# A Mamba and expert pipeline: the next batch prepared inside the running round, one operand of many VectorE operations in PSUM

## The edit

- The whole preparation of batch b+1, `entry` included, is now `prep`, spread over steps 0 to 14 of round b. u, zg and delta have two buffers, as have the B and C rows in DRAM. Only du is made later, by `input_scale`, one half at a time.
- The taps read the input projection where TensorE left it, in PSUM, instead of from a padded copy in SBUF; the tanh values and the softplus terms also stay in PSUM. The convolution moves from steps 17 to 27 to steps 7 to 10.
- The routing keeps copies or results of several operands in PSUM bank 5 (`s_ps`, `masked_ps`, `c_eq` and others), so that one operand of most of its operations is there. The comparisons go one token tile at a time.
- The routing stands at steps 3 to 16, the experts at steps 14 to 31 (two steps take two of them). An expert's first operation on VectorE goes between the two scans of a step, its second behind them.
- The scan pipeline runs on over the round's end. The sum over states on VectorE takes steps 14, 15 and 26 to 31 (before: 12 to 15 and 28 to 31).
- The hardware loops over rounds are written out, on all engines.

```diff
-SUMMED = 12
+ON_VECTOR = (14, 15) + tuple(range(26, KSTEP))
...
+    u = sb("u", [P, 2, DC, S])
+    zg = sb("zg", [P, 2, DC, S])
+    delta = sb("delta", [P, 2, DC, S])
...
+    c_eq = ps[:, 5, 0:E * E]
+    s_ps = ps[:, 5, 256:256 + 4 * E]
+    masked_ps = ps[:, 5, 400:400 + 4 * E]
...
+    PREP_END = 15
+    TURN_AT = 16
+    moe_at = [14 + (9 * j) // 10 for j in range(MOE)] + [KSTEP, KSTEP + 1]
+    paired = [j for j in range(MOE) if moe_at[j + 1] == moe_at[j]]
...
 # GpSimd
-            with pool.Fori(0, B) as b:
-                rnd(b)
+            input_part(0, 0)
+            for r in range(B):
                 for k in range(KSTEP):
                     if k + 1 < KSTEP:
-                        input_part(b, k + 1)
-                    output_part(b, k)
+                        input_part(r, k + 1)
+                    elif r + 1 < B:
+                        input_part(r + 1, 0)
+                    output_part(r, k)
...
 # VectorE
-            def conv(n, pair, j):
...
-                    last = V.scalar_tensor_tensor(u_raw[:, c, :], xpad[:, c, tap:tap + S], taps[:, c, tap:tap + 1],
-                                                  u_raw[:, c, :], ALU.mult, ALU.add)
...
+                def conv(c):
                     for j in range(1, TAPS):
...
+                        V.scalar_tensor_tensor(u[:, q, c, j:S], ps[:, 6 + c % 2, 0:S - j], taps[:, c, tap:tap + 1],
+                                               u[:, q, c, j:S], ALU.mult, ALU.add).then_inc(prep_vector.sem, 1)
...
+                if k == 7:
+                    conv(0)
+                if k == 8:
+                    conv(1)
+                    u_gate(0)
+                if k == 9:
+                    u_gate(1)
+                    z_gate(0)
+                    conv(2)
+                if k == 10:
+                    u_gate(2)
+                    z_gate(1)
+                    conv(3)
...
+                if k == 13:
+                    for c in (2, 3, 0, 1):
+                        after_tensor(f"dt{c}")
+                        V.tensor_scalar(delta[:, q, c, :], ps[:, 4 + c, :], b_dt[:, c:c + 1], 0.0, ALU.add, ALU.max).then_inc(prep_vector.sem, 1)
...
-                        step(V.tensor_tensor(ce, other, own, ALU.is_equal), f"ceq{h}")
-                        step(V.tensor_tensor(ce, ce, before, ALU.mult), f"ceql{h}")
...
+                        step(V.tensor_tensor(ce, other, own, ALU.is_equal), f"ceq{t}")
+                        step(V.tensor_tensor(ce, ce, lower[:], ALU.mult), f"ceql{t}")
...
-            with dve.Fori(1, B - 1) as b:
-                rnd(b, True, True)
...
+            for r in range(B):
+                for k in range(KSTEP):
+                    scan(r, k, 0)
+                    early = [j for j in range(MOE) if r and j not in paired and moe_at[j] + 1 == k]
+                    for j in early:
+                        expert_act(r - 1, j)
...
+                    scan(r, k, 1)
+                    for j in early:
+                        expert_weigh(r - 1, j)
...
+                    if r + 1 < B:
+                        prep(r + 1, k)
+                    if r:
+                        route(r - 1, k)
```

More of the change, by code:

```diff
@@ L209, in mamba_and_experts @@
-    scan_scalar = Steps(sem("scan_scalar"), [f"dA{k}_{i}" for k in range(KSTEP) for i in range(2)])
[L210 to L215, removed]
+    prep_tensor = Steps(sem("prep_tensor"), ["tok_lo", "tok", "mean", "var", "inv", "x0", "x1", "z0", "x2", "x3", "z1", "z2",
+                                             "xd", "z3", "dt2", "dt3", "dt0", "dt1"])
@@ new lines, in mamba_and_experts @@
+    du_vector = Steps(sem("du_vector"), ["du0", "du1"])
+    scan_scalar = Steps(sem("scan_scalar"), [f"dA{k}_{i}" for k in range(KSTEP) for i in range(2)])
+    scan_vector = Steps(sem("scan_vector"), [f"scan{k}_{i}" for k in range(KSTEP) for i in range(2)])
+    input_pool = Steps(sem("input_pool"), [f"dBu{k}" for k in range(KSTEP)])
+    output_pool = Steps(sem("output_pool"), [f"hC{k}" for k in range(KSTEP)])
+    sum_tensor = Steps(sem("sum_tensor"), [f"Y{k}" for k in range(KSTEP) if k not in ON_VECTOR])
@@ L230, in mamba_and_experts, with wait_summed @@
     TOK_LOADS, LOADS, EXPERT_LOADS = 16 * 5, 16 * 11, 16 * 4
[L231 to L239, removed]
+    PREP_END = 15
+    TURN_AT = 16
+    moe_at = [14 + (9 * j) // 10 for j in range(MOE)] + [KSTEP, KSTEP + 1]
+    paired = [j for j in range(MOE) if moe_at[j + 1] == moe_at[j]]
+    def wait_summed(eng, r, k):
+        steps = sum_vector if k in ON_VECTOR else sum_tensor
+        eng.wait_ge(steps.sem, steps.at(r, f"Y{k}"))
     with nc.Block() as block:
@@ L246, in load_x @@
             def load_x(b, hi):
[L248 to L254, removed]
+                if hi and b:
+                    sp.wait_ge(prep_tensor.sem, prep_tensor.at(b, "tok_lo"))
+                elif b:
+                    sp.wait_ge(prep_tensor.sem, prep_tensor.at(b - 1, "tok"))
+                dst = x_first_hi if hi and b == 0 else x_in[:]
+                sp.dma_start(dst, a["x"][b][:, hi * half:(hi + 1) * half, :]).then_inc(x_loaded[hi], 16)
             for dst, src in (
@@ L294, in rnd @@
[L294 to L310, removed]
@@ L312, in _ @@
-            load_x(1, 0)
-            rnd(0, True, True)
-            with sp.Fori(1, B - 2) as b:
-                rnd(b, True, True)
[L316 to L320, removed]
+                sp.dma_start(c_row[:, k % 2, :], bc_dram[r % 2, row:row + 1, :].to_broadcast([P, S])).then_inc(c_loaded[k % 2], 16)
@@ new lines, in _ @@
+            store_rows(0)
+            for r in range(B):
+                for k in range(KSTEP):
+                    load_b(r, k)
+                    if k:
+                        load_c(r, k - 1)
+                    elif r:
+                        load_c(r - 1, KSTEP - 1)
+                    if k == 4 and r + 1 < B:
+                        load_x(r + 1, 1)
+                    if k == 8 and r + 2 < B:
+                        load_x(r + 2, 0)
+                    if k == 8 and r + 2 == B:
+                        sp.wait_ge(prep_tensor.sem, prep_tensor.at(B - 1, "tok"))
+                        for dst, name in ((qkv_w, "qkv_w"), (o_w, "o_w")):
+                            sp.dma_start(dst, a[name].rearrange("(c p) o -> p c o", p=P)).then_inc(proj_loaded, 16)
+                    if k == 17 and r + 1 < B:
+                        store_rows(r + 1)
@@ L416, in scan_step, with decay @@
[L416 removed]
+            def decay(r, k):
                 half, n = divmod(k, NS)
[L418 to L421 removed]
                 for i in range(2):
+                    if k % NS == 0 and i == 0:
+                        act.wait_ge(prep_vector.sem, prep_vector.at(r, f"delta{half}"))
                     if k:
[L424 removed]
+                        act.wait_ge(scan_vector.sem, scan_vector.at(r, f"scan{k - 1}_{i}"))
+                    elif r:
+                        act.wait_ge(scan_vector.sem, scan_vector.at(r - 1, f"scan{KSTEP - 1}_{i}"))
@@ L468, in _ @@
             act.wait_ge(setup_vector.sem, setup_vector.at(0, "pad"))
-            for k in range(8, KSTEP):
-                front(0, k)
-            rnd(0, False, True)
-            with act.Fori(1, B - 1) as b:
-                rnd(b, True, True)
-            rnd(B - 1, True, False)
-            for k in range(MOE_AT):
+            for k in range(6, PREP_END):
+                prep(0, k)
+            decay(0, 0)
+            for r in range(B):
+                for k in range(KSTEP):
+                    if k + 1 < KSTEP:
+                        decay(r, k + 1)
+                    elif r + 1 < B:
+                        decay(r + 1, 0)
+                    if r:
+                        route(r - 1, k)
+                    if r + 1 < B:
+                        prep(r + 1, k)
+                    if r:
+                        for j in range(MOE):
+                            if moe_at[j] == k:
+                                expert_step(r - 1, j)
+            for k in range(TURN_AT):
                 route(B - 1, k)
@@ L499, in spread_tokens, with prep, after_scalar, after_vector @@
                 return last
-            def front(n, at):
-                half = XC // 2
-                if at <= 4:
-                    hi = at > 0
-                    first, end = (at - 1, at) if hi else (0, half)
-                    if not first:
-                        pe.wait_ge(x_loaded[hi], n * 16 + 16)
-                    for k in range(first, end):
-                        for o in range(HC):
-                            last = mm(ps[:, 6 + o, :], tok_w[:, hi * half + k, o * P:(o + 1) * P], x_tile(n, hi)[:, k, :],
-                                      not hi and k == 0, hi and k == half - 1)
-                    if end == half:
-                        last.then_inc(front_tensor.sem, 1)
-                if at == 5:
-                    pe.wait_ge(front_scalar.sem, front_scalar.at(n, "h"))
+            def prep(n, k):
```

(201 more changed lines are left out.)

595 lines of the change are left out of this document (258 added, 337 removed).

## The computation

```python
h = einsum('bhid,oi,od->bho', x, weighted_sum, weight)
h = h + mamba(layernorm(h)); h = h + experts(layernorm(h))

def mamba(x):                                    # 512 inner channels, 16 states
    x_in, z = split(x @ W_in, 2)
    u = silu(causal_conv_of_4_taps(x_in) + conv_b)
    dt_lr, Bm, Cm = split(u @ W_xproj, [16, 32])
    delta = softplus(dt_lr @ W_dt + b_dt)
    dA, dBu = exp(delta * A), delta * u * Bm     # for each channel and state
    h_t = dA_t * h_{t-1} + dBu_t                 # scan over the 512 tokens
    y = (sum over states of h * Cm + D_skip * u) * silu(z)
    return y @ W_out

def experts(x):                                  # 16 experts of width 128, 4 shared blocks of 128
    s = sigmoid(x @ gate.T)                      # best 2 of 4 groups, then best 4 experts, by ranks
    combine = 2.5 * s[top 4] / sum(s[top 4])
    return sum_e(combine_e * (silu(x @ up_e) @ down_e)) + silu(x @ shared_up) @ shared_down
```

## Where the time went without the edit

| what | value |
|---|---|
| time, median of 3 runs | 2824.0 us (2821.39 to 2830.84) |
| the profiled execution | 2833.76 us, span 2831.9 us |
| VectorE, TensorE, GpSimd, ScalarE busy in the span | 69%, 81%, 45%, 29% |
| a middle round, 730.2 to 971.5 us: VectorE, TensorE, GpSimd busy | 196.7, 191.8, 152.3 us |
| its first 27.9 us (the entry): VectorE, TensorE, GpSimd busy | 17.7, 26.3, 0.0 us |
| the last round, 1695.2 to 1905.0 us: VectorE, TensorE, GpSimd busy | 162.6, 154.3, 144.0 us |
| one product of GpSimd (128x1024) | 2.4 us, 64 in a round |

### Profiler output for the unedited kernel

The page is one execution under the profiler, slowest core; times in us unless marked ns, Lnnn a source line. Parts: engine busy times, 40 slices in busy tenths (PEclk is TensorE's granted clock), DMA queues, the critical chain, the costliest instruction groups (busy, mean ns, idle before and its releaser), DMA issues. The chain is left out here.

```text
span 2831.9 us, 19963 instructions
## 1 busy us (share of the span) xinstructions
PE 2306.9 (81%) x5348; PEld 1005.8 (36%) x5348; DVE 1953.4 (69%) x1855; ACT 812.7 (29%) x1138; POOL 1267.4 (45%) x544
## 2 busy tenths in 40 slices
PE   6756878768878877886887786597899999798999
PEld 2312423323333333332334332143344444343443
DVE  2586888697798778769778886974445999753000
ACT  2433423432432243243334224231142000120121
POOL 0795865667476476756647665680000000320000
PEclk8876889899888978998998896697999999999999
DMA  4432321222232132222222222220100000448231
GB/s 159 127 104 75 102 72 57 94 85 78 68 93 74 48 117 74 74 75 89 74 59 91 74 74 75 70 93 0 38 0 0 0 0 0 175 164 318 77 109 52
DMA packets 104291, 227.24 MB, mean 80 GB/s; under 512 B 14416, under 2 KB 25480, under 8 KB 97312
## 3 DMA queue, kind: packets, MB, share of 16 engines
q1 hardware_dynamic: 99376, 200.30, 22.5%
q10 hardware_dynamic: 2304, 16.78, 1.5%
q0 software_dynamic: 2544, 9.44, 0.9%
HBM read 201.83 MB, written 24.64 MB: 80 GB/s over the span
## 5 line engine op out<-in xcount | busy, mean ns | idle before, releaser
L345 POOL TENSOR_TENSOR scan_region<-scan_region,c_row 128x1024 f32<-128x1024 f32 x256 | 611.1, 2387 | 408.9 <-DVE scan_region L740 407.0
L339 POOL TENSOR_TENSOR scan_region<-du,b_row 128x1024 f32<-128x1024 f32 x256 | 624.2, 2440 | 263.3 <-DVE du L733 263.0
L740 DVE TENSOR_TENSOR_SCAN scan_region<-ps,scan_region 128x512 f32<-128x512 f32 x512 | 595.7, 1205 | 78.4 <-POOL scan_region L339 65.8
L426 ACT ACTIVATE ps<-delta,a_neg 128x512 f32<-128x512 f32 x512 | 351.5, 690 | 910.5 <-DVE scan_region L740 908.5
L486 PE MATMUL ps<-scan_region,ident 128*128 128x512 f32 x768 | 439.2, 703 | 134.0 <-POOL scan_region L345 122.0
L486 PE MATMUL ps<-mx,up_w 128*128 128x512 f32 x512 | 268.5, 650 | 92.5 <-DVE m_act L770 92.4
L486 PEld LDWEIGHTS ps<-scan_region,ident 128*128 128x128 f32 x768 | 163.4, 223 | 365.7 <-POOL scan_region L345 171.8
L770 DVE SCALAR_TENSOR_TENSOR m_act<-m_act,ps 128x512 f32<-128x512 f32 x160 | 109.7, 686 | 202.4 <-ACT m_act L446 201.4
L486 PE MATMUL ps<-m_act,down_w 128*128 128x512 f32 x512 | 245.2, 602 | 2.2 <-DVE m_act L775 2.2
L1444 POOL MEMSET base_f<- 128x128 f32 x1 | 0.2, 204 | 523.5 <-POOLq L981 523.5
L486 PEld LDWEIGHTS ps<-mx,up_w 128*128 128x128 f32 x512 | 97.1, 199 | 242.6 <-DVE m_act L770 155.2
(11 more groups left out here) (200 smaller groups left out, 3013.8 us busy)
## 6 DMA issues: line engine op xcount, KB each, us to landing
b_row<-bc_dram SPq DMA_DIRECT2D x256, 256.0 KB, 3.1
c_row<-bc_dram SPq DMA_DIRECT2D x256, 256.0 KB, 3.1
tw<-in_tw_dram SPq DMA_DIRECT2D x16, 1024.0 KB, 11.7
own_w<-mixed ACTq DMA_DIRECT2D x16, 1024.0 KB, 8.0
tw<-own_w SPq DMA_DIRECT2D x16, 1024.0 KB, 7.5
x_in<-in_x_dram SPq DMA_DIRECT2D x15, 1024.0 KB, 5.3
out_dram<-x_in POOLq DMA_DIRECT2D x8, 512.0 KB, 7.5
part_w<-base_part POOLq DMA_DIRECT2D x6, 512.0 KB, 6.8
```

What stands on the lines that cost most here:

```text
L339: nc.gpsimd.tensor_tensor(h[:, k % TILES], du[:, 2 * half:2 * half + 2, :], spread_over(b_row[:, k % 2, :], 2), ALU.mult)\
L345: nc.gpsimd.tensor_tensor(h[:, k % TILES], h[:, k % TILES], spread_over(c_row[:, k % 2, :], 2), ALU.mult)\
L426: A.activation(ps[:, 2 + i, :], delta[:, c, :], ACT.Exp, scale=a_neg[:, c, n:n + 1]).then_inc(scan_scalar.sem, 1)
L740: V.tensor_tensor_scan(v, ps[:, 2 + i, :], v, 0.0, ALU.mult, ALU.add).then_inc(scan_vector.sem, 1)
```

## A guess before measuring

Floors per round were GpSimd's 156 us and TensorE's some 170 us; 241 - 28 + 18 - 37 = 194 us, kept as 195 with in-order queues and three chains. Sum 2824 - 321 = 2503 us; predicted 2505 us, between 2430 and 2595.

## On the chip

Faster: a run takes 5.7% less time than it did.

The kernel after took 2662.65 us (median of 4 runs, 2653.09 to 2674.61), the kernel before 2822.69 us: a ratio of 0.943, with a 95% interval of 0.9385 to 0.9475. It is 160 us faster, where 319 were forecast, and the time lies outside the stated 2430 to 2595 us. The profiled execution of the kernel after is its fastest, 2653.09 us, so a round of it is, by estimate, 1.4 us shorter than in the median run.

What follows compares the result with a forecast made beforehand.

Steps and rivals of the forecast that it cites:

- This term: Routing on VectorE: small operations wait for GpSimd, each losing 2 us; one operand in PSUM saves about 25 us per round.
- the drain: Between batches: GpSimd's 27.9 us idle goes (28 us off the round), while about 18 us of VectorE's work stays.
- Twelve taps: Convolution on VectorE: reading one operand from PSUM saves 1.0 us per tap, 12 us per round.
- The floor of 170 us for TensorE: Per round: TensorE, busy for 192 us at a granted clock near 0.88, needs some 170 us at full clock.
- The first round: Round without routing: saves perhaps 5 us.
- The last round: Round that prepares nothing: saves about 40 us.
- the tail: End of the kernel, where GpSimd is idle: it stays, as do the later layers.
- the six middle rounds: Six full rounds, each kept at 195 us: save 46 us each, 276 us.
- slower rival: Rounds: waits between chains bind every step, 32 steps take 259 us, kernel about 2950 us; slower given 0.03.

## Review

### Why the prediction was half right

**The main cause of the measured gain is the routing with one operand in PSUM.** The kernel before with this part alone took 2673.94 us, ratio 0.9464; the whole change took 2662.65, ratio 0.943. In a round VectorE's small routing operations fell from 45.4 to 17.5 us, and the round from 241.7 to 218.7. The forecast had 25 us per round for this; 23.0 were measured. This term was right, and so, in the main, was the mechanism behind it, an operation that waits while GpSimd works. Not all of it is the operand pair: four operations with a single input in SBUF took 12.1 us of the 45.4 before, and the same four take 4.1 us in the kernel with this part alone, one of them with its input now in PSUM.

**The step that failed is the drain.** The prediction took the 27.9 us between two batches, in which GpSimd did nothing, off the round, and added the 18 us of VectorE in them again: 10 us gained. It had the row with TensorE, busy for 26.3 of these 27.9 us, and left it out of the sum. The row (length, then PE, PEld, DVE, ACT and POOL busy, granted clock, the share of the DMA engines and GB/s), and TensorE's longest work in the drain of the kernel before:

```profile
730.20:758.10 27.90, 26.25 (x57) 10.09 (x56) 17.67 (x18) 14.21 (x14) 0.00 (x1) 0.94 0.15 41
...
735.17 7.13 PE L486 MATMUL ps<-zg,w_out 128*128 128x512 f32 x16 [0.60 <-DVE u L756]
742.24 3.63 PE L486 MATMUL ps<-u,w_x 128*48 128x512 f32 x8
746.64 3.69 PE L486 MATMUL ps<-c_row,w_dt 16*128 16x512 f32 x8 [0.77 <-ACT c_row L405]
750.26 8.83 PE L486 MATMUL ps<-x_in,tok_w 128*128 128x512 f32 x16
```

This work was not removed but moved. The output projection (`w_out`) and the first half of the token projection (`tok_w`) now stand in steps 0 to 3 of the next round, which grew from 17.7 to 35.0 us; there VectorE waits 13.2 us for the routing's mean, which stands behind these projections in TensorE's queue. With six of eight chunks of the token projection left out, some 10 us of TensorE, the round fell by 10.0 us and the kernel to 2597.04 us. So TensorE's time was on the path there. Beside the cheap routing, the drain's removal and the cheap taps, for which the forecast had 10 and 12 us per round, bought 0.2 together: 218.7 us per round with the drain and the old taps, 218.5 with all of the change. No run took the drain out by itself.

**The terms were added as if they were independent.** Twelve taps were to save 12 us in a round. Each did fall from 1698 to about 746 ns, but eight of them left out altogether moved the round by 1.3 us. The routing in PSUM gains 151 us by itself; the other parts gain 80 us with the routing left in SBUF; together they gain 160. As the rows have it, each takes VectorE off a path on which TensorE and the chains of waits stand next: TensorE is busy for 185 of 219 us in a round after, VectorE for 154, GpSimd for 150. The floor of 170 us for TensorE supposed full clock all round; the granted clock was 0.88 in steps 4 to 13, and TensorE reached 185.

**The ends were taken too low and too high.** The first round gained 16 us (188.5 to 172.2), where 5 were forecast: it lost the drain as well, without a routing. The last round gained 16 of the forecast 40, and 10 came from the start and the tail. With 139 us from the six middle rounds, where 276 were forecast, that is the span's 181 us.

**What stays open** is steps 4 to 13. They take 75.5 us after, and 53.8 in the kernel with the cheap routing alone, since the preparation now stands in them: in the last round, which prepares nothing, the same steps take 46.1 us. No single engine was found that sets them. Without six table loads of ScalarE (7.7 us), with TensorE's projections ahead of its sums, or without eight taps (6 us), the round of the trace moved by 0.9 to 1.4 us, and the median of two runs each lay 15 to 25 us below that of the kernel after. The clock blurs these three: steps 4 to 6, the same work in all, took 20.8 us at a granted clock of 0.92 and 23.6 at 0.77, and the lower clock stood there in one of six rounds after, but in three to five of six in these kernels. That 2.8 us is more than any of them moved the round. So they show that none of the three sets the round by itself; what does, a mix of hops between four in-order queues or TensorE's time at the clock it gets, is argued and not shown. Nor was it measured what writing out the hardware loops does. The prediction's slower rival, waits between the chains that bind every step at 81 us for ten steps and give 2950 us, did not come: steps 4 to 13 took 75.5 us, the other 22 together 143.

### What to carry to other kernels

A stretch in which one engine idles need not be free: read there which engine is busy, and count its work, moved, against the gain. When several parts of a change relieve the same engine, price the first by its rows, and the others by what the next engine still lets through. A small operation that takes as long as another engine's large one may be waiting for it; look at where both end. Before an experiment that moves a round by a few us is read, compare the granted clock of the stretches: here it moved 2.8 us by itself.

### What the runs showed of the hardware

How an operation of VectorE waits for GpSimd can be read from the kernel before, in the timeline of VectorE:

```profile
802.11 2.27 DVE L823 TENSOR_TENSOR route_region<-route_region 128x64 f32<-128x64 f32 x1
804.31 2.38 DVE L824 TENSOR_TENSOR route_region<-route_region 128x64 f32<-128x64 f32 x1
...
809.06 0.20 DVE L826 TENSOR_TENSOR route_region<-route_region,lower 128x64 f32<-128x64 f32 x1
809.30 2.35 DVE L827 TENSOR_TENSOR route_region<-route_region 128x64 f32<-128x64 f32 x1
```

and of GpSimd:

```profile
801.95 2.35 POOL L345 TENSOR_TENSOR scan_region<-scan_region,c_row 128x1024 f32<-128x1024 f32 x1 [4.79 <-DVE scan_region L740]
804.26 2.34 POOL L339 TENSOR_TENSOR scan_region<-du,b_row 128x1024 f32<-128x1024 f32 x1
809.23 2.34 POOL L345 TENSOR_TENSOR scan_region<-scan_region,c_row 128x1024 f32<-128x1024 f32 x1 [2.62 <-DVE scan_region L740]
```

The operations at 802.11, 804.31 and 809.30 begin behind one of GpSimd and end 0.08 to 0.09 us behind its end; the one at 809.06 begins ahead of it and takes 0.20 us. The Trainium skill, in "SBUF — State Buffer", section "Who interferes with whom", says that an instruction of VectorE with two inputs in SBUF contends with one of GpSimd that reads SBUF, and that the one that issued second waits for the whole of the other. By that, the trace agrees, to within 0.1 us.

With one operand in PSUM the wait is gone, though GpSimd works. In round 3 of the kernel before with only the routing's operands moved to PSUM, 47 of the 50 routing operations began while GpSimd was at work, and all but three took at most 0.56 us. The three have a single input, in SBUF, and took 0.82 to 1.78 us, each to within 0.06 us of the end of GpSimd's operation. One of them, two of its neighbours, and GpSimd beside them:

```profile
751.90 0.22 DVE L831 TENSOR_TENSOR route_region<-route_region,ps 128x64 f32<-128x64 f32 x1
752.41 0.82 DVE L833 TENSOR_SCALAR route_region<-route_region 128x16 f32<-128x16 f32 x1
753.27 0.22 DVE L834 TENSOR_TENSOR route_region<-ps,route_region 128x64 f32<-128x64 f32 x1
...
750.86 2.35 POOL L345 TENSOR_TENSOR scan_region<-du,b_row 128x1024 f32<-128x1024 f32 x1
```

TensorE's granted clock fell where it had waited. In steps 7 to 9 of a round after:

```profile
760.47 1.98 PE L476 MATMUL ps<-h,ident 128*128 128x512 f32 x4
...
769.02 3.78 PE L476 MATMUL ps<-h,ident 128*128 128x512 f32 x4 [4.85 <-POOL h L327]
772.60 3.19 PE L476 MATMUL ps<-xc,w_in 128*128 128x512 f32 x4
775.62 1.88 PE L476 MATMUL ps<-h,ident 128*128 128x512 f32 x4
```

Busy time in three stretches of this (columns as in the four stretches above; the granted clock stands third from the end):

```profile
757.00:762.50 5.50, 5.35 (x13) 2.20 (x12) 3.96 (x5) 3.38 (x5) 4.60 (x3) 1.00 0.27 97
...
768.90:770.90 2.00, 1.88 (x3) 0.85 (x4) 1.90 (x6) 0.48 (x1) 2.00 (x2) 0.50 0.25 85
...
775.70:777.60 1.90, 1.90 (x6) 0.87 (x5) 0.93 (x2) 0.78 (x1) 1.59 (x1) 1.00 0.47 136
```

The same four instructions took 1.98 us at the upper of the two levels (2.4 GHz), 3.78 behind an idle time of 4.85 us, at the lower (1.2 GHz), and 1.88 at the upper again. So this wait cost twice: 4.85 us by itself, and 1.8 us or more by the slower work behind it.

A change of ScalarE's table cost little beyond its load:

```profile
738.06 1.29 ACT L353 ACTIVATE ps<-delta,a_neg 128x512 f32<-128x512 f32 x2
739.37 1.28 ACT L427 ACT_TABLE_LOAD   x1
740.67 0.26 ACT L427 ACTIVATE inv<-ps,eps 128x4 f32<-128x4 f32 x1
```

The load takes 1.28 us. It begins 0.02 us behind one operation, and the next begins 0.02 us behind the load. All six loads of this round begin so, and behind five of them the next operation begins as soon; behind the sixth it came 1.18 us later.
